# Streaming v for two blocks, moving the q and k units of block 2 into block 0, and reordering the loads behind it

**Trace summary.** The page is one execution under the profiler, slowest core; times in us unless marked ns, Lnnn a source line. Parts: engine busy times, 40 slices in busy tenths (PEclk is TensorE's granted clock), DMA queues, the critical chain, the costliest instruction groups (busy, mean ns, idle before and its releaser), DMA issues.

```text
span 391.0 us, 10729 instructions; the slowest of 8 cores (383.7 to 391.0 us)
## 1 busy us (share of the span) xinstructions
PE 369.7 (95%) x4082; PEld 286.1 (73%) x4082; DVE 161.9 (41%) x226; ACT 190.0 (49%) x383; POOL 148.4 (38%) x197
## 2 busy tenths in 40 slices
PE   6689989799999899999999999999999999998995
PEld 6568868375767788786788858886688578847885
DVE  2500003005458647760546334470536234625534
ACT  1215343543574565537445474536536742464470
POOL 3547221516275462643052800635043605251412
PEclk9999999899999999999999999999999999999998
DMA  7989997799800640440305011150304100200113
GB/s 167 186 114 159 154 178 163 103 186 225 244 2 5 171 153 2 161 163 2 110 3 216 2 38 73 62 159 0 109 2 163 55 2 32 80 0 2 57 54 109
DMA packets 16929, 37.75 MB, mean 97 GB/s; under 512 B 3290, under 2 KB 5466, under 8 KB 16880
## 3 DMA queue, kind: packets, MB, share of 16 engines
q1 hardware_dynamic: 9312, 26.01, 20.7%
q0 software_dynamic: 7568, 11.06, 19.3%
HBM read 39.74 MB, written 8.39 MB: 123 GB/s over the span
## 4 chain that ended last, share of the span: by engine, by line
PE 66%; DMA 18%; POOL 5%; issue 5%; DVE 4%; ACT 1%; SPq 1%; DVEq 0%; POOLq 0%; ACTq 0%
PE pr L808 38%; PE pr L819 11%; DMA RING<-x 6%; PE pr L671 5%; DMA WF<-wt 4%; DMA MASKT<-maskt 3%; DMA WK<-wk 3%; PE ps L849 2%; PE po L877 2%; DMA WV<-wv 2%; PE pr L891 1%; PE pr L832 1%; PE po L865 1%; PE pr L768 1%; POOL RING L977 1%
## 5 line engine op out<-in xcount | busy, mean ns | idle before, releaser
L940 POOL TENSOR_SCALAR VEO<-MVO 128x1 f32<-128x1 f32 x16 | 4.4, 277 | 148.0 <-DVE MVO L460 148.0
L499 DVE TENSOR_TENSOR SAB<-ps,MASKT 128x1024 bf16<-128x1024 f32 x32 | 39.2, 1224 | 48.5 <-PE ps L849 28.6
L660 ACT ACTIVATE UN<-pr,HALF 128x128 bf16<-128x128 bf16 x128 | 46.5, 471 | 16.1 <-PE pr L671 16.1
L808 PE MATMUL pr<-YT,WO 128*128 128x256 bf16 x448 | 51.9, 273 | 0.6 <-DVE SG L540 0.6
L819 PE MATMUL pr<-WV,XNT 128*128 128x512 bf16 x224 | 51.2, 379 | 0.0
L808 PEld LDWEIGHTS pr<-YT,WO 128*128 128x128 bf16 x448 | 43.0, 98 | 6.8 <-issue 1.9
L808 PE MATMUL pr<-XNT,WQ 128*128 128x256 bf16 x384 | 45.8, 273 | 0.0
L808 PE MATMUL pr<-XNT,WK 128*128 128x256 bf16 x384 | 45.0, 273 | 0.0
L808 PE MATMUL pr<-XNT,WF 128*128 128x256 bf16 x384 | 44.7, 273 | 0.0
L528 DVE SCALAR_TENSOR_TENSOR YT<-TH,UN 128x1024 bf16<-128x1024 f32 (+1 forms) x17 | 20.4, 1202 | 56.6 <-ACT UN L660 56.6
L808 PEld LDWEIGHTS pr<-XNT,WQ 128*128 128x128 bf16 x384 | 36.1, 98 | 7.0 <-issue 1.9
(11 more groups left out here) (115 smaller groups left out, 526.3 us busy)
## 6 DMA issues: line engine op xcount, KB each, us to landing
RING<-x SPq DMA_DIRECT2D x16, 512.0 KB, 7.5
RING<-xt SPq DMA_DIRECT2D x16, 512.0 KB, 4.4
y<-RING SPq DMA_DIRECT2D x14, 512.0 KB, 3.1
WQ<-wq POOLq DMA_DIRECT2D x8, 256.0 KB, 8.3
WK<-wk POOLq DMA_DIRECT2D x8, 256.0 KB, 9.8
WF<-wt POOLq DMA_DIRECT2D x8, 256.0 KB, 13.3
WV<-wv POOLq DMA_DIRECT2D x8, 256.0 KB, 10.2
WO<-wo POOLq DMA_DIRECT2D x8, 256.0 KB, 13.4
```

Source lines behind the costliest of these rows:

```text
L499: dve.tensor_tensor(out=SAB[:, w * 1024:(w + 1) * 1024], in0=PS[:], in1=MASKT[:, w * 1024:(w + 1) * 1024], op=ALU.mult).then_inc(s_mk, 1)
L660: ins = act.activation(out=UN[:, f * 128:(f + 1) * 128], in_=bank16(st)[:, f * 128:(f + 1) * 128], func=AF.Identity, bias=HALF[:, 8 + f:9 ...
L808: mm = pe.matmul(bank(st)[:, j * 256:(j + 1) * 256], WS[w][:, k * 1024 + oc * 128:k * 1024 + (oc + 1) * 128], src[:, k * 256:(k + 1) * 256 ...
```

**Timings so far.**

- time, median of 3 runs: 390.76 us (390.47 to 391.9)
- the profiled execution: 392.62 us; span of its slowest core 391.0 us
- spans of the 8 cores: 383.7 to 391.0 us, mean granted clock 0.993 to 0.999
- busy share of the span: PE 95%, PEld 73%, ACT 49%, DVE 41%, POOL 38%
- chain that ended last: PE 66%, DMA 18%, POOL 5%, issue 5%, DVE 4%

**Reference program.**

```python
xn = layernorm(x)
q, k, v = silu(xn @ Wq), silu(xn @ Wk), silu(xn @ Wv)      # 16 heads of 64
# per chunk of 128 positions, per head:
#   scores = (q k^T) * mask;  o = scores v + lam_q * (q kv);  kv = lam_c * kv + (k * lam_k)^T v
o = (o - mean) * rsqrt(var + eps) * gamma + beta
s = (o * sigmoid(xn @ Wg1 @ Wg2)) @ Wo
W' = W + up_aux @ (lora_up @ (lora_down @ down_aux))
g = silu(xn @ W'^T + b)
y = x + s * g
```

**Patch.** Wv is streamed for blocks 0 and 1 alike, as the other three weights are, and the v units of block 1 leave the part behind the streaming; the q and k units of block 2 and the gate of block 0 stand there in their place, behind the transposes of tiles 4 and 5. All of W and all of Wv are asked for before GpSimd turns to the statistics of tiles 4 and 5; SyncE asks for tile 4 once Wv tile 0 has landed (before: W tile 2) and for the mask once Wv tile 2 has (before: Wv tile 4). For the two streamed blocks the low-rank product of W is summed last instead of first into each bank, and its preparation ("lp", "lu", "t1") stands between the first W tiles. The two small factors travel as 64 extra, zero-padded columns of the two auxiliary matrices: four transfers instead of eight, and without the zeroing beforehand.

```diff
@@ -135,33 +135,28 @@
 def make_steps():
 
     s = [("ld", WQ, 0), ("ld", WQ, 1), ("ld", WQ, 2), ("xst", 0), ("xst", 1), ("xn", 0), ("xt", 0),
-         ("xn", 1), ("xt", 1), ("ld", WQ, 3), ("xst", 2), ("ld", WQ, 4), ("xst", 3), ("xn", 2), ("xn", 3)]
-    s += [("ld", w, k) for w in (WQ, WK) for k in range(8) if w != WQ or k >= 5] + [("small",)]
+         ("xn", 1), ("xt", 1), ("ld", WQ, 3), ("ld", WQ, 4), ("ld", WQ, 5), ("xst", 2), ("ld", WQ, 6),
+         ("ld", WQ, 7), ("xst", 3), ("xn", 2), ("xn", 3)]
+    s += [("ld", WK, k) for k in range(8)] + [("small",)] + [("ld", WF, k) for k in range(8)]
 
     s += [("st", WQ, 0, 0), ("st", WQ, 1, 0), ("xt", 2), ("st", WQ, 2, 0), ("xt", 3), ("st", WQ, 3, 0)]
     s += both(WQ) + [("lam",)]
-    s += [("st", WK, k, 0) for k in range(4)] + both(WK)
-    s += [("ld", WF, k) for k in range(8)] + [("ld", WV, k) for k in range(3)]
-    s += [("half",), ("lp",), ("lu", 0), ("lu", 1), ("t1", 0), ("t1", 1), ("xst", 4), ("xst", 5),
-          ("xn", 4), ("xn", 5)]
-    s += [("ld", WV, k) for k in range(3, 8)]
-    s += [("st", WF, k, 0) for k in range(4)] + both(WF)
-
-    for k in range(8):
-        s += [("st", WV, k, 0)]
-        if k in (1, 2):
-            s += [("xt", k + 3)]
-        if k in (3, 4):
-            s += [("gd", 0, k - 3)]
-        if k >= 4:
-            s += [("Q", 2, k - 4)]
+    s += [("st", WK, k, 0) for k in range(4)] + both(WK) + [("half",)]
+    s += [("ld", WV, k) for k in range(8)]
+
+    s += [("lp",), ("lu", 0), ("lu", 1), ("st", WF, 0, 0), ("t1", 0), ("st", WF, 1, 0), ("t1", 1),
+          ("st", WF, 2, 0), ("st", WF, 3, 0)]
+    s += both(WF)
+    s += [("xst", 4), ("xst", 5), ("xn", 4), ("xn", 5)]
+
+    s += [("st", WV, k, 0) for k in range(4)] + both(WV)
     s += [("ld", WO, k) for k in range(6)] + [("qh", 0), ("kvd", 0), ("qh", 1), ("ld", WO, 6),
                                               ("ld", WO, 7)]
 
-    s += [("s", 0, 0), ("V", 1, 0), ("s", 0, 1), ("kt", 0), ("V", 1, 1), ("qkv", 0),
-          ("sv", 0), ("kvm", 0), ("ost", 0), ("kvd", 1), ("V", 1, 2), ("s", 1, 0), ("V", 1, 3),
-          ("s", 1, 1), ("kt", 1), ("no", 0), ("K", 2, 0), ("nt", 0), ("K", 2, 1), ("qkv", 1), ("sv", 1),
-          ("kvm", 1), ("ost", 1), ("kvd", 2), ("K", 2, 2), ("y", 0), ("K", 2, 3),
+    s += [("s", 0, 0), ("xt", 4), ("xt", 5), ("s", 0, 1), ("kt", 0), ("Q", 2, 0), ("qkv", 0),
+          ("sv", 0), ("kvm", 0), ("ost", 0), ("kvd", 1), ("gd", 0, 0), ("gd", 0, 1), ("Q", 2, 1), ("s", 1, 0),
+          ("Q", 2, 2), ("s", 1, 1), ("kt", 1), ("no", 0), ("Q", 2, 3), ("nt", 0), ("K", 2, 0), ("qkv", 1), ("sv", 1),
+          ("kvm", 1), ("ost", 1), ("kvd", 2), ("K", 2, 1), ("y", 0), ("K", 2, 2), ("K", 2, 3),
           ("no", 1), ("qh", 2), ("qh", 3)]
     s += block_steps(1, four("V", 2) + four("O", 0) + four("F", 2))
     for b in range(2, NB - 3):
...
-    LUPB = mk("LUPB", [50, 64], BF16)
-    LDB = mk("LDB", [100, 64], BF16)
     assert cur <= 229344, f"sbuf over budget: {cur}"
 
-    DAUXB = mk("DAUXB", [100, 1024], BF16, at=off["SAB"])
-    UAUXB = mk("UAUXB", [50, 1024], BF16, at=off["SAB"] + 2048)
+
+    DAUXB = mk("DAUXB", [100, 1088], BF16, at=off["YT"])
+    UAUXB = mk("UAUXB", [50, 1088], BF16, at=off["SAB"])
 
 
...
-                    sp.wait_ge(s_w[{4: (WF, 2), 6: (WV, 7)}[e[1]]], 16)
+                    sp.wait_ge(s_w[{4: (WV, 0), 6: (WO, 2)}[e[1]]], 16)
...
-                sp.wait_ge(s_w[(WV, 4)], 16)
+                sp.wait_ge(s_w[(WV, 2)], 16)
                 for dst, src in ((LAMQB, dlamqb), (MASKT, dmaskt)):
...
-        def low_rank(b, u, bank0, bank1):
+        def low_rank(b, u, bank0, bank1, last=False):
 
             for j in range(2):
                 for r, out in ((0, bank0), (1, bank1)):
                     oc = 2 * (u + r) + j
-                    pe.matmul(out[:, j * 256:(j + 1) * 256],
-                              U4[64 + 32 * r:96 + 32 * r, oc * 128:(oc + 1) * 128],
-                              D4[b % 2][64 + 32 * r:96 + 32 * r, :],
-                              start=(j == 0), stop=False, tile_position=(64 + 32 * r, 0))
+                    mm = pe.matmul(out[:, j * 256:(j + 1) * 256],
+                                   U4[64 + 32 * r:96 + 32 * r, oc * 128:(oc + 1) * 128],
+                                   D4[b % 2][64 + 32 * r:96 + 32 * r, :],
+                                   start=(j == 0 and not last), stop=(j == 1 and last),
+                                   tile_position=(64 + 32 * r, 0))
+                    if j == 1 and last:
+                        mm.then_inc(s_u, 1)
 
...
-                    if k == 0 and w == WF and u % 2 == 0:
-                        if u == 0:
-                            pe.wait_ge(*EMPTIED[("t1", b)])
-                        if b == 1:
-                            pe.wait_ge(*bank_free(("st", "F", b, u + 1)))
-                        else:
-                            pe.wait_ge(*EMPTIED[("st", "K", 0, u + 1)])
-                        low_rank(b, u, stream_bank(w, b, u), stream_bank(w, b, u + 1))
...
-                                           start=(k == 0 and j == 0 and w != WF),
-                                           stop=(k == 7 and j == 1))
-                    if k == 7:
+                                           start=(k == 0 and j == 0),
+                                           stop=(k == 7 and j == 1 and w != WF))
+                    if k == 7 and w != WF:
                         mm.then_inc(s_u, 1)
+                    elif k == 7 and u % 2 == 1:
+                        if u == 1:
+                            pe.wait_ge(*EMPTIED[("lu", 1)])
+                            pe.wait_ge(*EMPTIED[("t1", b)])
+                        low_rank(b, u - 1, stream_bank(w, b, u - 1), stream_bank(w, b, u), last=True)
...
-                                   DAUXB[:, k * 128:(k + 1) * 128], LDB[:],
+                                   DAUXB[:, k * 128:(k + 1) * 128], DAUXB[:, E:E + 64],
                                    start=(k == 0), stop=(k == 7))
...
-                for i in range(2):
-                    pool.dma_start(out=LDB[:, 32 * i:32 * i + 4], in_=dldown).then_inc(s_c, 16)
-                    pool.dma_start(out=LUPB[:, 32 * i:32 * i + 4], in_=dlup).then_inc(s_c, 16)
...
+    def beside(aux, factor):
+        z = np.zeros((aux.shape[0], 28), dtype=f32)
+        return cont(np.concatenate([aux, factor, z, factor, z], axis=1))
+
```

More of the change, by code:

```diff
@@ L193, in build @@
     dcol = nc.dram_tensor("cols", [128, 48], F32, kind="ExternalInput").ap()
[L194 to L197, removed]
+    ddaux = nc.dram_tensor("daux", [100, E + 64], F32, kind="ExternalInput").ap()
+    duaux = nc.dram_tensor("uauxt", [50, E + 64], F32, kind="ExternalInput").ap()
     dmaskt = nc.dram_tensor("maskt", [128, H * CH], BF16, kind="ExternalInput").ap()
@@ L278, in build @@
     s_cols = sem("cols_loaded")
-    s_zero = sem("factors_zeroed")
     s_m = sem("mask_loaded")
@@ L599, in act_program @@
             elif kind == "lp":
-                act.wait_ge(s_c, 8 * 16)
+                act.wait_ge(s_c, 4 * 16)
                 act.wait_ge(*summed(st))
@@ L743, in pe_program @@
                                            XNT[b][:, k * 256:(k + 1) * 256],
-                                           start=(k == 0 and j == 0 and w != WF),
-                                           stop=(k == 7 and j == 1))
-                    if k == 7:
+                                           start=(k == 0 and j == 0),
+                                           stop=(k == 7 and j == 1 and w != WF))
+                    if k == 7 and w != WF:
                         mm.then_inc(s_u, 1)
+                    elif k == 7 and u % 2 == 1:
[3 more added lines that the diff above has]
+                        low_rank(b, u - 1, stream_bank(w, b, u - 1), stream_bank(w, b, u), last=True)
             elif kind == "lp":
                 pe.wait_ge(*bank_free(st))
-                pe.wait_ge(s_c, 8 * 16)
+                pe.wait_ge(s_c, 4 * 16)
                 for k in range(8):
                     mm = pe.matmul(bank(st)[:, k * 64:(k + 1) * 64],
-                                   DAUXB[:, k * 128:(k + 1) * 128], LDB[:],
+                                   DAUXB[:, k * 128:(k + 1) * 128], DAUXB[:, E:E + 64],
                                    start=(k == 0), stop=(k == 7))
@@ L758, in pe_program @@
                 pe.wait_ge(*bank_free(st))
-                pe.matmul(bank(st)[64:128, :], LUPB[:], UAUXB[:, h * 512:(h + 1) * 512],
+                pe.matmul(bank(st)[64:128, :], UAUXB[:, E:E + 64], UAUXB[:, h * 512:(h + 1) * 512],
                           start=True, stop=True, tile_position=(0, 64)).then_inc(s_u, 1)
@@ L900, in pool_program @@
         pool.wait_ge(s_expo, 1)
-        pool.memset(LDB[:], 0.0).then_inc(s_zero, 1)
-        pool.memset(LUPB[:], 0.0).then_inc(s_zero, 1)
         for st in STEPS:
@@ L914, in pool_program @@
             elif kind == "small":
-                pool.wait_ge(s_zero, 2)
```

(6 more changed lines are left out.)

**Outcome.** The kernel now needs 1.1% less time.

| | before | after |
|---|---|---|
| time, median of 4 runs | 391.24 us (390.47 to 391.9) | 386.84 us (386.58 to 387.25) |
| ratio, 95% interval | | 0.9889 (0.9866 to 0.9913) |
| spans of the 8 cores, profiled execution | 383.7 to 391.0 us | 383.6 to 385.3 us |

A forecast was written before the change was run, and what follows sets the result against it. TensorE was taken to bound the kernel almost everywhere. Savings of 3, 0.8 and perhaps 0.5 us made 4.3, less a 2 us bubble: 2.3 us net, 390.8 to 388.5 us, range 385.0 to 391.8.

The forecast's parts named there:

- the bubble: Between the last streamed v matmul and block 2's first q unit: 4.5 us of ScalarE against 2.5 of TensorE, costing 2 us.
- I expect 3 of the 3.7 us: TensorE idle from 72 to 76 us plus granted-clock falls, about 3.7 us, mostly ended by late Wv tiles; 3 us go.
- perhaps 0.5 us more from the four small transfers fewer: Loading stage: issuing four small transfers fewer was to save perhaps another 0.5 us.
- 0.8 of the 1.15 us: TensorE idle from 48 to 52 us around the low-rank work ahead of W, 1.15 us; 0.8 us expected to go.
- the strongest way to slower: Tiles 4 and 5 and the mask land late, bubble grows to 7 us with a clock drop: 394 us; slower 0.14.
- the one for the mask: VectorE's longest wait was taken to be for the mask, which should land before the scores; no size given.
- the gaps of the first 90 us: TensorE's own gaps in the loading stage, said to come from the casting weight queue.

**Why the prediction was right, and where it was off.**

The forecast was 388.5 us (385.0 to 391.8), faster by over 0.5% at 0.50; the kernel took 386.84 us against 391.24. The direction, the place and the wait (Wv tiles asked for late, because GpSimd stood behind the statistics of tiles 4 and 5) were right. The gain was 4.4 us against 2.3, and no single term accounts for the difference: by the runs that the points below tell, the weights brought 4.4 us where 3 + 0.5 were expected, the low-rank work 1.5 where 0.8 was, and the bubble cost 1.3 where 2 was. All three errors point the same way. The split rests on one time that is the mean of two executions 1.0 us apart, so each share is known to some 0.5 us (an estimate from that spread).

- **Main cause: the weight stream.** With the transfers alone changed (Wq tiles earlier, four small transfers fewer, all of Wv asked for before the statistics of tiles 4 and 5) and every matmul left in place, the kernel took 387.0 us, mean of two executions, against 391.4: the whole 4.4 us. With Wv put back behind those statistics, and tile 4 and the mask tied to the loads they had before, the otherwise changed kernel took 392.1 us, no gain (ratio 1.0016). GpSimd issues in order, so a wait for two tiles' statistics (9.1 us on the slowest core before) held up five Wv tiles, and the mask behind them.
- **Where it was off: "I expect 3 of the 3.7 us", plus "perhaps 0.5 us more from the four small transfers fewer".** That step took the one wait that the profile named on one core and its clock drop, and counted the stream's earlier start as a remainder. The Wv order alone gave 0.5% (389.01 us). The early stream alone (Wq order and four small transfers together) gave 0.8% (388.08 us), 3.0 us where 0.5 was allowed, and the early Wq order wasn't in the sum at all. What the step missed is a path: W tile 2 lands earlier, so tiles 4 and 5 of x are asked for earlier (47.82 us against 53.52 on the slowest cores), so their statistics and the Wv tiles behind them come earlier too (63.91 us against 69.12). How those 3.0 us divide between the Wq order and the small transfers wasn't tried. What the runs do show is that in every profile with four small transfers TensorE waited 0.3 us ahead of the product that needs the small factors, and with eight up to 3.7 us.
- **The low-rank work: "0.8 of the 1.15 us".** About 1.5 us once the weights came early (387.0 to 385.53 us when it was summed last on top of the early weights, with the mask asked for earlier in the same step; TensorE's waits around it fell from 1.5 to 0.3 us), and nothing alone (391.56 us, ratio 1.0005): TensorE then came to W earlier and waited 2.1 us for its tiles. The gain of a quicker engine depended on the transfers being fixed first.
- **The bubble: "a bubble of 2 us" of idle TensorE behind the streamed v.** Its size was right: TensorE stood idle 2.1 us there, waiting for ScalarE's transposed tiles, gate and v units. With v of block 1 taken out of the streaming again (and tile 4 asked for as before) that idle time was gone and the median core ended 2 us sooner. The kernel took 385.53 us, 1.3 us less than with the whole change, because the slowest core gained less than the median one. The granted clock stayed at 1.00 through the bubble; a clock drop there was part of the strongest way to slower.
- **The sum:** -4.4 us from the weight stream, -1.5 us with the low-rank work, +1.3 us from streaming v for two blocks. These are differences between neighbouring runs, so that they add up to the gain is no check of them.
- **What the prediction didn't say:** it argued from the slowest core alone. The cores of the kernel before ended between 383.7 and 391.0 us, and the quickest had no wait for Wv at all: it asked for its last five Wv tiles at 63.72 us, not 69.12. On such a core the change saves some 1.2 us of low-rank idle time and adds 2.1 us of bubble, so it has nothing to gain (383.7 and 383.6 us for the quickest core). The gain is that the slow cores became like it.
- **Two readings that were wrong.** VectorE's longest wait from 60 to 100 us was not the one for the mask (19.8 us) but one of 42.0 us for a tile of x:

```profile
DVE BSX L456 <- DMA RING<-x: 44.0, 2, 42.0
```

The conclusion held: after the change nothing waited for the mask. And the gaps of the first 90 us came only in part from the weight queue: on the slowest core, weights ended 4.6 of TensorE's 12.7 us of listed waits; 3.4 us were for the identity matrix that SyncE loads, 2.4 us for normalised tiles of x.

**What to carry to other kernels.**

Look along an issuing engine's list for waits that have nothing to do with the next transfer: a transfer placed behind someone else's data wait is late by that wait, and moving only the requests may give what a reordering of the compute seems to promise. Follow such a wait to its start: here it led by way of the statistics and a tile of x back to an earlier weight tile, so an earlier stream shortened it too. With several cores, read the spans by core first; what differs between the quickest core and the slowest shows what there is to gain without touching the compute. Try the parts of a combined change alone: one part (here the streaming of v) can cost what another earns.

**What the runs showed of the hardware.**

Small transfers were slow in a busy queue. In the kernel before, the factors of 0.8 and 0.4 KB took as long from issue to landing as matrices of 100 to 200 KB (median in the last column, us):

```profile
DAUXB<-daux POOLq DMA_DIRECT2D x1, 200.0 KB, 9.2
UAUXB<-uauxt POOLq DMA_DIRECT2D x1, 100.0 KB, 9.2
...
LDB<-ldownt POOLq DMA_DIRECT2D x2, 0.8 KB, 8.9
LUPB<-lup POOLq DMA_DIRECT2D x2, 0.4 KB, 9.6
```

Each also held GpSimd for about 0.55 us. The Trainium skill (DMA: Bandwidth & Descriptors, section on the anatomy of a transfer on the GpSimd path) gives a fixed cost of about 2.0 us for a transfer. What the kernel had to wait for is the measured 8.9 to 9.6 us, with the DMA engines busy throughout the stretch (the profile gives their mean busy share as 1.06 from 30 to 40 us and 1.15 from 40 to 50 us). What the time beyond the fixed cost went to, no run here shows.

Eight cores that run the same program on inputs of the same size, with no traffic between them, ended over 7 us apart in one execution (383.7 to 391.0 us) while the transfers were late, and within 1.7 us (383.6 to 385.3) once they were not. Why some cores get their transfers later than others, no run here shows.
